# A fused cross-attention and mixture-of-experts kernel: vector-engine work in the prologue, and the router's rows turned by DMA transfers

### Which function is being tuned?

```python
# x, ctx: (64, 128, 256); 16 heads of 16, window of 16; 8 experts, top 2, capacity
x = x + tanh(g_xattn) * window_attention(layernorm(x), ctx)   # q from x, k and v from ctx
def ffn(x):                                    # x = layernorm(x), 8192 rows
    logits = xf @ w_g.T                        # 256 -> 8: the router
    top_logits, top_idx = top_k(logits, 2)
    probs = softmax(top_logits)
    # rows go to their experts, up to a capacity
    h = square(relu(buf @ c_fc)); y = h @ c_proj
    return sum(y[top_idx, rank] * probs)
x = x + tanh(g_ffn) * ffn(layernorm(x))
```

### What was edited?

In the prologue VectorE writes the zeros of `qd`'s second half alone, makes the low half of the first turned rows straight from PSUM (GpSimd did it from a kept copy), and fills the first group's `qd` by four masked copies that write zeros and values together, in place of eight transfers. The queries' matmuls now go before the keys'. For the router, ScalarE writes the high f16 half of `xn2`, GpSimd the low half one round later, one DMA transpose per row turns both halves, and TensorE multiplies pairs of f16 halves one round later than before; the router's weights are split once.

```diff
 # sync
-            sp.wait_ge(qd_zero, 2)
-            heads_of_q(0, 0)
+            sp.wait_ge(qd_zero, 1)
...
+                if valid(k, r, 3):
+                    b = (r - 3) % 2
+                    sp.wait_ge(x2_hi, cnt(k, r - 3))
+                    sp.wait_ge(x2_lo, cnt(k, r - 3))
+                    if valid(k, r, 5):
+                        sp.wait_ge(lg_ps, cnt(k, r - 5))
+                    sp.dma_start_transpose(x2T[:, b], x2_hl[:, b].rearrange("p h d -> p (h d)")).then_inc(x2T_in[b], 16)
 # gpsimd
             rstd_in(0, 0)
-            pool.memset(qd[:, 1], 0.0).then_inc(qd_zero, 1)
             split_c(0, 0)
-            low_part(0, 0, 0)
             rstd_in(0, 4)
...
+            def low_x2(k, r):
+                b = r % 2
+                pool.wait_ge(x2_hi, cnt(k, r))
+                if r >= 2:
+                    pool.wait_ge(x2T_in[b], 16 * (r // 2))
+                pool.tensor_tensor(x2_hl[:, b, 1], xn2[:, b], x2_hl[:, b, 0], ALU.subtract).then_inc(x2_lo, 1)
+
             def step(k, r):
+                if valid(k, r, 3):
+                    low_x2(k, r - 3)
 # scalar
                 act.activation(xn2[:, b], x1[:, b], ACT.Identity, bias=shift2[:, 0:1], scale=rstd2[:, 0:1]).then_inc(xn2_done, 1)
+                act.wait_ge(xn2_done, cnt(k, r))
+                if r >= 2:
+                    act.wait_ge(x2T_in[b], 16 * (r // 2))
+                act.activation(x2_hl[:, b, 0], xn2[:, b], ACT.Copy).then_inc(x2_hi, 1)
...
+            prep(0, 0, 1)
             prep(0, 0, 2)
-            prep(0, 0, 1)
             prep(0, 0, 3)
             norm_out(0, 4, range(GB))
             weights(0, 0)
+            act.wait_ge(wo_in, 32)
+            act.activation(wg_hl[:, 0], wg_sb[:, :, :], ACT.Copy, scale=WS).then_inc(wg_hi, 1)
...
-                if valid(k, r, 3):
-                    act.wait_ge(x2T_ps, cnt(k, r - 3))
-                    act.activation(x2T[:, :, :], ps_m[:, D:2 * D].rearrange("p (c n) -> p c n", c=DC), ACT.Copy).then_inc(x2T_done, 1)
 # tensor
-            for part in (2, 1, 3):
+            for part in (1, 2, 3):
                 prep(0, 0, part)
...
-            def turn_x2(k, r):
-                for c in range(DC):
-                    i = pe.transpose(ps_m[:, D + c * P:D + (c + 1) * P], xn2[:, r % 2, c * P:(c + 1) * P], ident)
-                i.then_inc(x2T_ps, 1)
             def route(k, r):
-                pe.wait_ge(x2T_done, cnt(k, r))
+                pe.wait_ge(x2T_in[r % 2], 16 * (r // 2 + 1))
...
                 for c in range(DC):
-                    i = pe.matmul(ps_m[:, D:D + E], x2T[:, c], wg_sb[:, c], start=(c == 0), stop=(c == DC - 1))
+                    for a, w in ((0, 0), (0, 1), (1, 0)):
+                        i = pe.matmul(ps_m[:, D:D + E], x2T[:, r % 2, a * DC + c], wg_hl[:, w, c], start=(c == 0 and a == 0 and w == 0),
+                                      stop=(c == DC - 1 and a == 1))
...
-                if valid(k, r, 3):
-                    route(k, r - 3)
+                if valid(k, r, 4):
+                    route(k, r - 4)
 # vector
+            def low_x(k, r):
+                dve.wait_ge(xT_hi, gcnt(k, r))
+                dve.tensor_tensor(xT_hl[:, 1], ps_g[:, :, :], xT_hl[:, 0], ALU.subtract).then_inc(xT_lo, 1)
+
+            def masks_of_q(g):
+                dve.wait_ge(q_lo, 1)
+                for v in range(V4):
+                    i = dve.tensor_scalar(qd[:, g, :, :, :, v].rearrange("p a c n s -> p (a c n) s"), q_hl[:, :, :, :].rearrange("p a c (n s) -> p (a c n) s", s=QB),
+                                          vmask[:, v:v + 1], None, ALU.mult)
+                i.then_inc(qd_first, 1)
-            dve.memset(qd[:, 0], 0.0).then_inc(qd_zero, 1)
+            dve.memset(qd[:, 1], 0.0).then_inc(qd_zero, 1)
...
+            low_x(0, 0)
...
+            low_q(0, 0)
+            masks_of_q(0)
+            low_k(0, 0)
             dve.wait_ge(dve_ln, 2)
             norm_in(0, 4, range(GB))
...
-            low_k(0, 0)
-            low_q(0, 0)
```

More of the change, by code:

```diff
@@ L162, in build_kernel @@
         xn2 = sa("xn2", [P, 2, D])
-        x2T = sa("x2T", [P, DC, P])
+        x2_hl = sa("x2_hl", [P, 2, 2, D], F16)
+        x2T = sa("x2T", [P, 2, 2 * DC, P], F16)
+        wg_hl = sa("wg_hl", [P, 2, DC, E], F16)
         var_e = sa("var_e", [P, GB])
@@ L182, in build_kernel @@
         c_hi, c_lo, xb_done = sem("c_hi"), sem("c_lo"), sem("xb_done")
-        q_ps, q_hi, q_lo, qd_zero = sem("q_ps"), sem("q_hi"), sem("q_lo"), sem("qd_zero")
+        q_ps, q_hi, q_lo, qd_zero, qd_first = sem("q_ps"), sem("q_hi"), sem("q_lo"), sem("qd_zero"), sem("qd_first")
         qd_in = [sem(f"qd_in{i}") for i in range(2)]
@@ L193, in build_kernel @@
         y_ps, x1_done, st2_done, xn2_done = sem("y_ps"), sem("x1_done"), sem("st2_done"), sem("xn2_done")
-        x2T_ps, x2T_done, lg_ps, lg_done = sem("x2T_ps"), sem("x2T_done"), sem("lg_ps"), sem("lg_done")
+        x2_hi, x2_lo, lg_ps, lg_done = sem("x2_hi"), sem("x2_lo"), sem("lg_ps"), sem("lg_done")
+        x2T_in = [sem(f"x2T_in{i}") for i in range(2)]
+        wg_hi, wg_lo = sem("wg_hi"), sem("wg_lo")
         x1_out = [sem(f"x1_out{i}") for i in range(2)]
@@ L216, in valid @@
             return not isint(k) or (8 * k + r - lag >= 0 and 8 * k + r - lag < B)
-        LAGS = 3
+        LAGS = 4
         def schedule(eng, step):
@@ L231, in at, with fcnt @@
             return [4 * g for g in range(1, NGROUP) if first(g) + lag == r]
+        def fcnt(r, part):
+            return 2 * (r // 4) + (0 if part == 0 else 1)
         def before_scores(r, lag):
@@ L345, in _ @@
             for b in range(2):
+                sp.wait_ge(x2T_in[b], 16 * (B // 2))
+            for b in range(2):
                 sp.wait_ge(wp_out[b], 16 * (B // 2))
@@ L354, in _ @@
                 sp.wait_ge(c_in[g], 16 * (NGROUP // 2))
-                sp.wait_ge(qd_in[g], 128 * (NGROUP // 2))
+                sp.wait_ge(qd_in[g], 128 * (NGROUP // 2 - 1 + g))
         @block.gpsimd
@@ L379, in low_part @@
                 g = (r // 4) % 2
-                pool.wait_ge(full_done, gcnt(k, r, 2) - (1 if part == 0 else 0))
+                pool.wait_ge(full_done, fcnt(r, part))
                 if part == 0:
@@ L473, in prep @@
                     act.activation(xT_hl[:, 0], ps_g[:, :, :], ACT.Copy).then_inc(xT_hi, 1)
-                    keep_full(k, r, 0)
+                    if r >= 4:
+                        keep_full(k, r, 0)
                 if part == 1:
                     act.wait_ge(q_ps, gcnt(k, r))
-                    if r >= 4:
-                        act.wait_ge(qd_in[1 - g], 128 * ((r - 4) // 8 + 1))
+                    if r >= 8:
+                        act.wait_ge(qd_in[1 - g], 128 * (r // 8))
+                    elif r == 4:
+                        act.wait_ge(qd_first, 1)
                     else:
@@ L513, in norm2 @@
                     act.wait_ge(xn2_out[b], 16 * (4 * k + r // 2))
-                    act.wait_ge(x2T_ps, cnt(k, r - 2))
+                    act.wait_ge(x2_lo, cnt(k, r - 2))
                 act.activation(xn2[:, b], x1[:, b], ACT.Identity, bias=shift2[:, 0:1], scale=rstd2[:, 0:1]).then_inc(xn2_done, 1)
+                act.wait_ge(xn2_done, cnt(k, r))
+                if r >= 2:
+                    act.wait_ge(x2T_in[b], 16 * (r // 2))
+                act.activation(x2_hl[:, b, 0], xn2[:, b], ACT.Copy).then_inc(x2_hi, 1)
             def high_piece(k, r):
@@ L587, in prep @@
                         pe.wait_ge(v_hi, gcnt(k, r - 4))
-                        pe.wait_ge(full_done, gcnt(k, r - 4, 2))
+                        pe.wait_ge(full_done, fcnt(r - 4, 3))
                     for c in range(DC):
@@ L654, in scores @@
                 if b == 0:
-                    pe.wait_ge(qd_in[g], 128 * (r // 8 + 1))
+                    if r == 0:
+                        pe.wait_ge(qd_first, 1)
+                    else:
+                        pe.wait_ge(qd_in[g], 128 * (r // 8 + g))
                     pe.wait_ge(k_hi, gcnt(k, r))
@@ L713, in project_o @@
                 pe.wait_ge(oT_done, cnt(k, r))
-                if not isint(k) or r >= 2:
-                    pe.wait_ge(x2T_done, cnt(k, r - 2))
                 if not isint(k) or r >= 1:
@@ L720, in project_o @@
                     pe.wait_ge(bias_sum, 1)
-                if not isint(k) or r >= 3:
-                    pe.wait_ge(lg_done, cnt(k, r - 3))
+                if r >= 4:
+                    pe.wait_ge(lg_done, cnt(k, r - 4))
                 for v in range(2):
@@ L725, in project_o, with route @@
                 i.then_inc(y_ps, 1)
-            def turn_x2(k, r):
-                for c in range(DC):
-                    i = pe.transpose(ps_m[:, D + c * P:D + (c + 1) * P], xn2[:, r % 2, c * P:(c + 1) * P], ident)
-                i.then_inc(x2T_ps, 1)
-            def route(k, r):
-                pe.wait_ge(x2T_done, cnt(k, r))
-                if not isint(k) or r >= 1:
```

(25 more changed lines are left out.)

### What does the profiler show before the change?

The page is one execution under the profiler, slowest core; times in us unless marked ns, Lnnn a source line. Parts: engine busy times, 40 slices in busy tenths (PEclk is TensorE's granted clock), DMA queues, the critical chain, the costliest instruction groups (busy, mean ns, idle before and its releaser), DMA issues.

```text
span 1453.2 us, 43956 instructions
## 1 busy us (share of the span) xinstructions
PE 1317.9 (91%) x15550; PEld 1081.8 (74%) x15551; DVE 1034.0 (71%) x2252; ACT 919.0 (63%) x1686; POOL 730.5 (50%) x744
## 2 busy tenths in 40 slices
PE   4789999999999998467999999999999999999996
PEld 2566766777767677321788888888888888888885
DVE  5678888888888889698556566566666565656663
ACT  3577777777777776467455565655555555556563
POOL 5455555555555554201356555555555555655553
PEclk9899999999999999755899999999999999999998
DMA  5336555555555545591345444444454444444442
GB/s 180 86 91 164 147 152 152 154 157 147 151 147 150 143 118 147 176 337 56 64 76 83 73 82 75 83 75 83 73 81 78 78 79 75 83 75 81 74 83 37
DMA packets 311458, 161.59 MB, mean 111 GB/s; under 512 B 229504, under 2 KB 290080, under 8 KB 310240
## 3 DMA queue, kind: packets, MB, share of 16 engines
q1 hardware_dynamic: 284000, 120.47, 32.5%
q0 software_dynamic: 27264, 38.41, 16.2%
HBM read 72.28 MB, written 53.23 MB: 86 GB/s over the span
## 4 chain that ended last, share of the span: by engine, by line
PE 51%; DMA 0%; issue 0%; POOL 0%; SPq 0%; ACT 0%; DVE 0%; POOLq 0%
PE pe_h L1365 26%; PE pe_y L1379 26%; DMA rows_in<-xn_rows,idx_st 0%; DMA xe_T<-xe_hl 0%; POOL out_rows L1293 0%; SPq L1263 0%; DVE xe_hl L1421 0%; ACT xe_hl L1316 0%; ACT y_sb L1327 0%; POOL rows_in L1283 0%; DVE idx_st L1409 0%; POOLq L1292 0%; SPq L1259 0%
## 5 line engine op out<-in xcount | busy, mean ns | idle before, releaser
L1365 PE MATMUL pe_h<-xe_T,we_sb 128*128 128x256 f16 x3408 | 420.4, 274 | 13.6 <-DMA xe_T<-xe_hl 13.4
L1379 PE MATMUL pe_y<-we_sb,h_hl 128*128 x3408 | 418.1, 273 | 0.0
L1427 DVE TENSOR_TENSOR sq_sb<-r_sb 128x512 f32<-128x512 f32 x284 | 195.9, 690 | 278.8 <-ACT r_sb L1337 278.8
L1365 PEld LDWEIGHTS pe_h<-xe_T,we_sb 128*128 x3408 | 334.1, 98 | 54.6 <-issue 15.0
L1379 PEld LDWEIGHTS pe_y<-we_sb,h_hl 128*128 128x128 f16 x3408 | 333.5, 98 | 38.6
L1283 POOL DMA_INDIRECT rows_in<-xn_rows,idx_st x142 | 161.1, 1134 | 366.4 <-DVE idx_st L1409 335.3
L1337 ACT ACTIVATE r_sb<-pe_h 128x512 f32<-128x512 f32 x284 | 167.6, 590 | 186.7 <-PE pe_h L1365 186.7
L1293 POOL DMA_INDIRECT out_rows<-y_sb,idx_st x142 | 251.4, 1771 | 57.6 <-issue 42.4
L1430 DVE TENSOR_TENSOR h_hl<-sq_sb,h_hl 128x512 f16<-128x512 f32 x284 | 196.5, 692 | 11.6 <-DVE sq_sb L1427 0.6
L1341 ACT ACTIVATE h_hl<-r_sb 128x512 f16<-128x512 f32 x284 | 179.1, 630 | 9.0
L1327 ACT ACTIVATE y_sb<-pe_y,p_st 128x256 f32<-128x256 f32 x142 | 67.1, 474 | 120.4 <-PE pe_y L1379 111.8
(11 more groups left out here) (160 smaller groups left out, 1873.1 us busy)
## 6 DMA issues: line engine op xcount, KB each, us to landing
wp_raw<-in_w SPq DMA_DIRECT2D x64, 256.0 KB, 4.6
w_split<-wp_s SPq DMA_DIRECT2D x64, 256.0 KB, 4.1
we_sb<-w_split SPq DMA_DIRECT2D x8, 2048.0 KB, 14.9
xg<-in_x SPq DMA_DIRECT2D x16, 512.0 KB, 5.0
cg<-in_ctxT SPq DMA_DIRECT2D x16, 512.0 KB, 5.3
qd<-q_hl SPq DMA_DIRECT2D x128, 64.0 KB, 3.6
out_rows<-x SPq DMA_DIRECT2D x64, 128.0 KB, 4.1
xn_rows<-xn SPq DMA_DIRECT2D x64, 128.0 KB, 1.8
```

The lines of the kernel that those rows point to most:

```text
L1365: i = pe.matmul(ps_h[:, c % 2, half * MT:(half + 1) * MT], weights(v, w, ci * F + f * P, P), xT[:, b, a, ci], start=(ci == 0 and w == 0 an ...
L1379: i = pe.matmul(ps_y[:, b, s, 0:D], h_hl[:, c % HR, a, half * MT + s * P:half * MT + (s + 1) * P], weights(v, w, at, D), start=(c == 0 and ...
L1427: dve.tensor_tensor(sq_sb[:, c % 2], r_sb[:, c % 2], r_sb[:, c % 2], ALU.mult).then_inc(sq_done, 1)
```

### How long did it take before?

| what | value |
|---|---|
| time, median of 3 runs | 1455.1 us (1452.18 to 1457.31) |
| the profiled execution: its own time, its span | 1455.0 us, 1453.2 us |
| busy share: PE, VectorE, ScalarE, GpSimd | 91%, 71%, 63%, 50% |
| busy us in the stretch 0 to 20 us: PE, DVE, ACT, POOL | 3.80, 13.12, 7.89, 15.14 |
| busy us in 20 to 40 us | 12.33, 8.48, 6.18, 4.11 |
| busy us in 300 to 400 us (attention) | 90.53, 88.14, 78.33, 55.48 |
| granted clock in 20 to 40, 40 to 60, 300 to 400 us | 0.90, 0.76, 1.00 |

### What did the forecast say?

No engine alone was taken to limit the attention: VectorE is nearly full, waiting for ScalarE's pT and TensorE's head outputs. 1455.1 - 9 (prologue) + 2 (loop, net) + 2 (end) = 1450 us, range 1442 to 1459.

### Did it help?

The kernel needs nearly the same time, 0.21% more.

The changed kernel takes 1458.15 us (median of 22 runs, 1451.41 to 1461.86) against 1454.51 us for the kernel before (22 runs, 1452.18 to 1458.78): a ratio of 1.0021, with a 95% interval of 1.0012 to 1.0031. It is slower by a little, where 1450 us were forecast. The profiled execution took 1461.5 us (span 1459.7 us), 3.4 us above the median.

What follows compares the result with a forecast made beforehand.

Steps and rivals of the forecast that it cites:

- The prologue: Before the loop: scores start near 29 to 30 us instead of 38.90, carried through the first softmax: 9 us gained.
- The copy behind the second norm: Attention loop, ScalarE: copy plus semaphore turn ahead of pT adds some 0.45 us in one round of four, 7 us lost.
- TensorE's lost turns: Attention loop: two f32 turns fewer ahead of the head outputs gain some 0.35 us per group, 5 us over 15 groups.
- The longer end: Last router rows: GpSimd's low half and a transfer of at least 1.2 us replace turn and copy, 2 us lost.
- The strongest way to the other side: Attention: 64 extra queued transfers hold ScalarE's weight splitting and softmax, 0.16 us per round, 10 us more, 1460 us; slower 0.16.

### Why was the prediction wrong?

The main cause of the outcome: the turning of the router's rows by transfers costs 9.8 us by itself (1464.33 us with it alone, against 1454.5 before), and the prologue gains 8.5 us by itself (1446.06 us with it alone). The router's part costs so much because it makes TensorE's rounds thinner and ScalarE's chain of copies longer at once: with both, in the whole change, the granted clock in the attention falls from 1.00 to between 0.91 and 0.95, and the copy adds 0.46 us to one round of four.

The attention works in groups of four rounds. Their lengths are read from the starts of one instruction that every round has, VectorE's sum of the weights; before, they are 8.75, 6.8, 8.9 and 10.25 us.

- **The prologue: 9 us gained were forecast.** The time came out as said: with this part alone the kernel is 8.5 us faster. In part that is luck. The first scores of the changed kernel start at 27.82 us instead of 38.90, 11.1 us earlier where 9 were forecast, and with the prologue alone the lead at the last sum of weights is 10.1 us. Then 3.1 us are lost in a place that the prediction did not have, the loop that builds the router's table.
- **The copy behind the second norm: 0.45 us per group of four rounds, 7 us in all, was forecast.** Right. The third round of a group goes from 8.91 to 9.37 us where the clock is full; over 15 groups this is 6.9 us. With the copy taken away from there, the round was 8.91 us again, though the kernel as a whole was slower (1473.91 us, and 1474.85 with dead transposes on TensorE as well), because the copy then waited for a transfer, 2.35 us in the one round read closely.
- **TensorE's lost turns: 0.35 us per group, 5 us in all, were forecast as a gain.** This is the step that failed. The gain is there where the clock is full, but only 0.22 us per group (10.25 to 10.03 us in the fourth round), 3.3 us over 15 groups. What was left out is that TensorE's missing work, with the longer wait for the group's normed rows, is followed by a lower clock, so that the turns taken off cost more than they gave. In four of eleven groups the fourth round was 11.05 to 11.35 us long instead of 10.0, and in the one read closely the matmuls of the head outputs took 1.47 us instead of 0.88. Two dead transposes of the identity in place of the turns brought the clock from 0.91-0.95 to 0.98-1.00, and the time from 1458.15 to 1454.65 us. Since the dead turns also give the 3.3 us back, the low clock costs about 3.5 + 3.3 = 6.8 us, an estimate. The rounds agree: eleven groups take 8.6 us more than before; the copy makes 5.1 of it and the lost turns save 2.4, which leaves 5.9 us for the low clock.
- **The longer end: 2 us were forecast.** About right. From the last sum of weights to the last logits it is 14.45 us before (592.44 to 606.89) and 15.79 after (593.57 to 609.36), 1.3 us more; TensorE waits 3.48 and 2.69 us there for the last two transfers.
- **The strongest way to the other side that was named, transfers in the queue that hold ScalarE's weight splitting,** is not what happened. That wait is 1.5 us in 300 us before and 1.8 after.

Together, against the prologue alone: 6.9 - 3.3 + 6.8 + 1.3 = 11.7 us, where 1458.15 - 1446.06 = 12.1 were measured. The 6.8 in it is taken from the times, so this tests only the copy and the end. The traces, one execution of each kernel, also show what such a sum has not. From before to after, the first sum of weights comes 10.9 us earlier; then 2.8 us are lost in the first ten rounds, 8.2 from the tenth to the 53rd, 1.0 to the last sum, 1.3 to the last logits, 3.1 in the table's loop and 0.9 in the experts: 6.5 us more in the span (1453.2 and 1459.7 us), where the medians differ by 3.6.

The Trainium skill, page "TensorE: Matmul & The Clock Gate", section "A second HAM failure mode: psum-queue depth-cycling", describes a kernel in which the engine "micro-idles between MM groups frequently enough that HAM oscillates" (HAM is that page's name for what grants the clock). The cycling through PSUM that it names is not what was changed here, but this trace agrees in kind: the clock goes from 1.00 to 0.50 and back within the attention, after an idle time of 1.16 us and at the start of another of 0.80 us in the same round.

Left open: whether the thinner router or the longer idle time ahead of the normed rows does more to the clock, since the dead turns fill the router's place and shorten the idle time at once (from 1.16 to 0.94 us). The idle time alone does not tell where the clock falls: it is 1.15 or 1.16 us in all eleven groups, and in three of them the clock stays at 1.00 in that round. A long round can also have another cause: the kernel with the prologue alone has one of 10.95 us at a clock of 1.00. The first rounds are also not settled: the query matmuls of the second group took 5.08 us in the changed kernel and 2.75 before, but a long first round (15.08 us between the first two sums, against 12.80 before) is also in the kernel with the prologue alone, and not in the one with dead turns, which acts only later.

Lastly, the table's loop. It takes 49.6 us from its first to its last `at_row` before and with the router's part alone, and 52.7 in all six kernels that have the new prologue: from about the 40th of its 128 turns on, every eighth takes longer, 0.68 us instead of 0.39, with a pause of 0.20 us on VectorE in which it waits for nothing that the profile shows. The loop's code is not touched, so the 3.1 us come with the prologue's part and are lost from its gain; why is not shown.

### What carries over to other kernels?

Work taken off TensorE was a gain here only where the engine kept its clock: where it already waits in every group of rounds, look at the granted clock of a stretch of a few us after the longest wait before counting the saving, and try dead matmuls as a test. A copy that stands ahead of what ends another engine's longest wait is paid in full in that round (0.42 us of copy, 0.46 us of round), though its engine was busy for only 76 to 78% of the time. And when two changes are made at once, run each alone: here a gain of 8.5 us and a loss of 9.8 looked like a change that does nothing.

### What did the runs show of the hardware?

- Adding 0.38 us of dead transposes to each round made the kernel 3.5 us faster (1458.15 to 1454.65 us), while TensorE's granted clock in the attention went from 0.91-0.95 to 0.98-1.00.
- A long round came with the low clock: in the changed kernel and in the one with the router's part alone, the seven fourth rounds of 11.05 us and more are just those behind a third round with a mean clock of 0.70 to 0.73.
- A transfer that turns 128 x 512 f16 values takes 1.2 us in the queue (median) and lands after 2.4 to 6.7 us, 4.2 in the median. Two f32 turns on TensorE take 0.38 to 0.44 us.
- With the 64 transfers the DMA share of the attention rose from 0.58-0.60 to 0.72-0.77 while the bytes per second rose only from about 153 to 165 GB/s.
- A loop whose code was not touched took 52.7 us in all six kernels with the new prologue and 49.6 in both without it.
